# A graph network kernel on one core: the low fp16 part in one subtraction, and the evacuation of a window placed ahead of the next one-hot tiles

### Which function is being tuned?

```python
def _L0_gnn_ref(h, relvectors, w_ih, w_hh, b_ih, b_hh, edge_src, edge_dst, edge_rel):
    msg = h[edge_src] + relvectors[edge_rel]
    red = jax.ops.segment_sum(msg, edge_dst, num_segments=h.shape[0])
    return _gru_cell(red, h, w_ih, w_hh, b_ih, b_hh)
...
def _L1_gnn_ref(x, W, b, edge_index):
    xt = jnp.einsum('ni,oi->no', x, W) + b
    out = jax.ops.segment_sum(xt[src], tgt, num_segments=num_nodes)
    deg = jax.ops.segment_sum(jnp.ones_like(tgt, dtype=x.dtype), tgt, num_segments=num_nodes)
    return out / (deg + 1.0)[:, None]
...
x = x + _L0_gnn_ref(_layernorm(x), ..., src, dst, edge_type_16)
x = x + _L0_ffn_ref(_layernorm(x)[None], ...)[0]
x = x + _L1_gnn_ref(_layernorm(x), L1_gnn_W, L1_gnn_b, edge_index)
x = x + _L1_ffn_ref(_layernorm(x)[None], ...)[0]
```

### What does the change do?

The low part is written by VectorE's subtraction itself, in fp16 and at the scale of the high part; the pass of ScalarE that multiplied it by 2048 and rounded it, the tile between them and its semaphore are gone, and the evacuations no longer divide the low sums by 2048. In layer 0 (`with_types`) VectorE now evacuates window t before it builds the early one-hot tiles (at most eight blocks) of window t + 1; the order in the second graph layer stays.

```diff
@@ table 1, VectorE
-                            dve.wait_ge(s_hi, 2 * g + half + 1)
-                            dve.wait_ge(s_lo, TURN_CREDIT + 2 * g - 2)
-                            nc.vector.tensor_tensor(rest_[:, half, 0:k, :], h4_[:, lo:lo + k, :],
-                                                    part_[:, lo:lo + k, 0:D], ALU.subtract).then_inc(s_r1, 1)
+                            dve.wait_ge(s_hi, TURN_CREDIT + 2 * g + half + 1)
+                            nc.vector.tensor_tensor(part_[:, lo:lo + k, D:2 * D], h4_[:, lo:lo + k, :],
+                                                    part_[:, lo:lo + k, 0:D], ALU.subtract).then_inc(s_lo, 1)
@@ table 1, ScalarE
-                    def low():
-                        for half, lo, k in halves(w):
-                            act.wait_ge(s_r1, 2 * g + half + 1)
-                            nc.scalar.activation(part_[:, lo:lo + k, D:2 * D], rest_[:, half, 0:k, :], ACT.Copy,
-                                                 scale=SCALE).then_inc(s_lo, 1)
@@ act_d5
-            for half, lo, k in halves(w):
-                act.wait_ge(S["r1_done"], CREDIT + 2 * g + half + 1)
-                nc.scalar.activation(part[:, lo:lo + k, D:2 * D], rest[:, half, 0:k, :], ACT.Copy,
-                                     scale=SCALE).then_inc(S["lo_done"], per_half(w))
@@ dve_d5
-                dve.wait_ge(S["lo_done"], CREDIT + 2 * g)
-                nc.vector.tensor_tensor(rest[:, half, 0:k, :], h4[:, lo:lo + k, :],
-                                        part[:, lo:lo + k, 0:D], ALU.subtract).then_inc(S["r1_done"], per_half(w))
+                nc.vector.tensor_tensor(part[:, lo:lo + k, D:2 * D], h4[:, lo:lo + k, :],
+                                        part[:, lo:lo + k, 0:D], ALU.subtract).then_inc(S["lo_done"], per_half(w))
@@ evacuate1
-            sum_chain[0].link(nc.vector.tensor_scalar(red4[:, i, 0:D], sums[:, D:2 * D], 1.0 / SCALE, None, ALU.mult))
+            sum_chain[0].link(nc.vector.tensor_copy(red4[:, i, 0:D], sums[:, D:2 * D]))
@@ dve_gather
                 dve_onehots(dve, q, t, True)
+                if q.with_types:
+                    evacuate(dve, g, i)
                 if i < GW - 1 or isinstance(t, int):
                     dve_onehots(dve, q, t + 1, False)
                 else:
                     with dve.If(t + 1 < NT):
                         dve_onehots(dve, q, narrow(t + 1, 0, NT - 1), False)
-                evacuate(dve, g, i)
+                if not q.with_types:
+                    evacuate(dve, g, i)
@@ evacuate2
-            sum_chain[0].link(nc.vector.tensor_scalar(total_, sums[:, D:2 * D], 1.0 / SCALE, inv_deg[:, ds(t, 1)],
-                                                   ALU.mult, ALU.mult))
+            sum_chain[0].link(nc.vector.tensor_scalar(total_, sums[:, D:2 * D], inv_deg[:, ds(t, 1)], None, ALU.mult))
```

More of the change, by code:

```diff
@@ L220, in program @@
         part = sb("part", [P, GW, PARTS * D], F16, layer0)
-        rest = sb("rest", [P, 2, 2, D], F32, layer0)
         def wt(name, shape):
@@ L275, in program @@
         is_high, is_low = (sb(f"is_{n}", [G_ROWS, 1], F32, setup) for n in ("high", "low"))
-        turns = [(stats, mean_var, stdev, rstd, h4, part, rest),
+        turns = [(stats, mean_var, stdev, rstd, h4, part),
                  (sb("stats_b", [P, GW, 6], F32, setup), sb("mean_var_b", [P, GW, 2], F32, setup),
                   sb("stdev_b", [P, GW], F32, setup), sb("rstd_b", [P, GW], F32, setup),
-                  h4_in, sb("part_b", [P, GW, PARTS * D], F16, setup),
-                  sb("rest_b", [P, 2, 2, D], F32, setup))]
+                  h4_in, sb("part_b", [P, GW, PARTS * D], F16, setup))]
         def table1_groups(eng, stages):
@@ L313, in program @@
         s_hi = sem("s_hi")
-        s_r1 = sem("s_r1")
         s_lo = sem("s_lo")
@@ L415, in stages @@
                 def stages(g, w, buffers):
-                    _, mean_var_, stdev_, _, h4_, part_, rest_ = buffers
+                    _, mean_var_, stdev_, _, h4_, part_ = buffers
                     def high():
@@ L423, in high @@
                                                  ACT.Copy).then_inc(s_hi, 1)
-                    def low():
-                        for half, lo, k in halves(w):
-                            act.wait_ge(s_r1, 2 * g + half + 1)
-                            nc.scalar.activation(part_[:, lo:lo + k, D:2 * D], rest_[:, half, 0:k, :], ACT.Copy,
-                                                 scale=SCALE).then_inc(s_lo, 1)
-                    return [lambda: ln_sqrt(act, s_var, s_std, g, w, mean_var_, stdev_, True), high, low]
+                    return [lambda: ln_sqrt(act, s_var, s_std, g, w, mean_var_, stdev_, True), high]
                 act.wait_ge(loads_done, 16 * n)
@@ L448, in _ @@
                 act.sem_inc(s_lo, TURN_CREDIT)
+                act.sem_inc(s_hi, TURN_CREDIT)
                 table1_groups(act, stages)
@@ L616, in stages @@
                 def stages(g, w, buffers):
-                    stats_, mean_var_, stdev_, rstd_, h4_, part_, rest_ = buffers
+                    stats_, mean_var_, stdev_, rstd_, h4_, part_ = buffers
                     def variance():
@@ L627, in normalise @@
                         nc.vector.tensor_scalar(ln_rstd[:, ds(g * GW, w)], rstd_[:, 0:w], 1.0 / SCALE, None, ALU.mult)
-                        dve.wait_ge(s_lo, TURN_CREDIT + 2 * g - 2)
+                        dve.wait_ge(s_hi, TURN_CREDIT + 2 * g - 2)
                         ln_apply(g * GW, w, h4_, mean_var_, rstd_).then_inc(s_h, 1)
@@ L858, in program @@
                  "lg_ready ex_ready mm_ready em_ready gates_ready gT_ps gT_sb spread_ps gated l3_ps x2_var x2_std "
-                 "h2_ready hi_done r1_done lo_done table2_out").split()
+                 "h2_ready hi_done lo_done table2_out").split()
         S = {n: sem("d_" + n) for n in names}
@@ L1279, in _ @@
                 sum_chain[0] = Chain(dve, "g1_sum_chain", 1)
-                dve.sem_inc(S["r1_done"], CREDIT)
                 for at in (G_ONE, G_AGAIN + E0):
```

### What did one profiled run look like?

The page is one execution under the profiler, slowest core; times in us unless marked ns, Lnnn a source line. Parts: engine busy times, 40 slices in busy tenths (PEclk is TensorE's granted clock), DMA queues, the critical chain, the costliest instruction groups (busy, mean ns, idle before and its releaser), DMA issues. The chain is left out here.

```text
span 3594.1 us, 51175 instructions
## 1 busy us (share of the span) xinstructions
PE 2375.6 (66%) x12252; PEld 1636.3 (46%) x12253; DVE 1572.9 (44%) x4082; ACT 777.8 (22%) x1371; POOL 1838.2 (51%) x2042
## 2 busy tenths in 40 slices
PE   1135566777876777777334455667767699999992
PEld 1013234444544444444111122333333599999992
DVE  5512333345344444443212234445566455455445
ACT  1200012122222222223100000000101244444440
POOL 0376766555444433330477777777765244444440
PEclk7555577787887888888555566666777799999996
DMA  5333323222122212110333333333333222212216
GB/s 134 101 104 91 104 85 90 76 78 73 55 72 65 62 50 59 52 49 12 95 105 103 104 105 108 107 106 112 113 97 94 78 66 67 65 44 66 65 44 225
DMA packets 157878, 303.64 MB, mean 84 GB/s; under 512 B 47334, under 2 KB 91785, under 8 KB 157721
## 3 DMA queue, kind: packets, MB, share of 16 engines
q0 software_dynamic: 85984, 234.74, 22.5%
q1 hardware_dynamic: 40876, 36.11, 3.3%
q10 hardware_dynamic: 30860, 31.40, 2.7%
HBM read 261.73 MB, written 40.39 MB: 84 GB/s over the span
## 5 line engine op out<-in xcount | busy, mean ns | idle before, releaser
L728 POOL DMA_INDIRECT rows<-table,srcT x1568 | 1536.1, 980 | 984.1 <-PE bank L791 485.5
L788 PE MATMUL bank<-rows,onehot 128*128 x1952 | 724.6, 496 | 663.7 <-POOLq L721 605.8
L788 PEld LDWEIGHTS bank<-rows,onehot 128*128 x1952 | 225.2, 115 | 1072.5 <-issue 973.4
L754 DVE SCALAR_TENSOR_TENSOR onehot<-iota_row,tbase,dstT 128x512 f16 x488 | 366.9, 753 | 739.6 <-PE bank L788 268.8
L1744 PE MATMUL bank<-xe_high,W_high 128*128 128x256 f32 x864 | 252.5, 292 | 30.3 <-DVE xe_low L1822 30.0
L1794 ACT ACTIVATE hid<-bank,b 128x256 f32<-128x256 f32 x432 | 181.7, 472 | 347.4 <-PE bank L1746 347.4
L1830 DVE TENSOR_TENSOR hid_low<-hid,hid_high 128x512 fp32r<-128x512 f32 x216 | 149.7, 693 | 235.4 <-ACT hid_high L1798 235.4
L1745 PE MATMUL bank<-xe_low,W_high 128*128 128x256 f32 x864 | 250.5, 290 | 0.0
L1746 PE MATMUL bank<-xe_high,W_low 128*128 128x256 f32 x864 | 250.3, 290 | 0.0
L1744 PE MATMUL bank<-W_high,hid_high 128*128 128x256 f32 x864 | 248.3, 287 | 0.0
L1746 PE MATMUL bank<-W_high,hid_low 128*128 128x256 f32 x864 | 243.7, 282 | 0.0
(11 more groups left out here) (346 smaller groups left out, 3868.7 us busy)
## 6 DMA issues: line engine op xcount, KB each, us to landing
rows<-table,srcT POOLq DMA_INDIRECT x1568, 2.8
W<-in_L_ffn_W_dram SPq DMA_DIRECT2D x14, 1024.0 KB, 7.7
y<-results ACTq DMA_DIRECT2D x12, 1024.0 KB, 9.8
x_res<-in_x_dram SPq DMA_DIRECT2D x1, 6144.0 KB, 40.7
table<-part ACTq DMA_DIRECT2D x12, 512.0 KB
normal<-xn ACTq DMA_DIRECT2D x12, 512.0 KB, 3.3
out_dram<-x_res SPq DMA_DIRECT2D x12, 512.0 KB
table<-part SPq DMA_DIRECT2D x6, 512.0 KB, 2.9
```

The lines of the kernel that those rows point to most:

```text
L728: nc.gpsimd.indirect_dma_start(out=rows[:, k % (M * U), :], out_offset=None, in_=q.table, in_offset=bass.IndirectOffsetOnAxis(srcT[:, k:k ...
L754: last = nc.vector.scalar_tensor_tensor(onehot[:, ds(slot, U), :], iota_row[:, :].unsqueeze(1).to_broadcast([P, U, P]), base, dstT[:, ds(k ...
L788: last = nc.tensor.matmul(sums[:, :], hot, ring_rows[:, ds(row0 + s * PARTS * D, PARTS * D)], start=False, stop=False, skip_group_check=True)
```

### How fast was the old version?

| | before |
|---|---|
| time, median of 3 runs | 3595.51 us |
| lowest and highest | 3590.92, 3595.66 us |
| the profiled execution's own time, its span | 3595.71, 3594.1 us |
| TensorE busy | 2375.6 us (66%) |
| VectorE busy | 1572.9 us (44%) |
| ScalarE busy | 777.8 us (22%) |
| GpSimd busy | 1838.2 us (51%) |
| one-hot tiles, line 754, x488 | 366.9 us, 753 ns each |
| gathers, line 728, x1568 | 1536.1 us, 980 ns each |

### What was predicted before the run?

The prediction took VectorE to pace the table loop and its order in layer 0 to decide. It summed 31 + 1 - 21, about 11 us less, to 3585 us, range 3560 to 3612.

### Did it help?

New time over old: 1.0181, so slower.

| | before | after |
|---|---|---|
| time, median of 8 runs | 3595.59 us | 3662.07 us |
| lowest and highest | 3590.21, 3605.24 us | 3658.34, 3664.40 us |
| ratio, after to before | | 1.0181, 95% interval 1.0169 to 1.0193 |
| span of the profiled execution | 3594.1 us | 3662.6 us |
| TensorE's mean granted clock | 0.757 | 0.745 |

The change makes the kernel 66.5 us slower, 1.8%. Nearly all of it has been lost when layer 0's last window ends: 61.3 us by the traces, at 1704.4 us of the span instead of 1643.1.

What follows compares the result with a forecast made beforehand.

Steps and rivals of the forecast that it cites:

- gain of 31 us in the later groups: Layer 0's later groups: less TensorE idle time from the earlier evacuation, 3.5 us in each of 9 groups, about 31 us.
- 1 us elsewhere: Table loop, paced by VectorE: dropping ScalarE's rescaling pass saves only 1 us, for its tail.
- loss of 21 us in the early ones: Layer 0's three early groups: tiles and issue time now precede VectorE's GRU work; TensorE waits about 7 us in each.
- the early step d4: Early groups of layer 0: the prediction does not name this step and books no separate loss for it.
- TensorE's idle time ahead of the second window would go: Later groups: TensorE's 8.36 us of idle time before the next window mostly turns into a wait for VectorE's next step.
- moving 3.5 us forward: Later groups: the evacuation moves about 3.5 us forward (1089.02 to 1092.56), with VectorE's work before its next step unchanged in sum.
- 1.5 us as a net gain at the second window: Later groups, second window: 1.5 us of the 3.5 us gain counted for each of 9 groups.
- The microsecond a group: Later groups: 1 us gained where the evacuation overlaps VectorE's 2.72 to 3.43 us of issue time on registers.
- The 1 us a group ahead of the GRU products: Later groups: 1 us a group gained ahead of the GRU products, part of the 3.5 us.
- this idle time would turn into a wait for the next piece of VectorE's work: Later groups: most of TensorE's idle time, 4.25 us before the sums' transposes, becomes a wait for VectorE's next step.
- VectorE paces the table loop: Table loop: VectorE keeps its subtraction and sets the pace, so only 1 us is gained, for its tail.
- The way to the other side that the prediction named: Layer 0: VectorE's unchanged chain swallows later gains, early groups lose 21 us, giving 3615 us; chance of slower 0.25.

### Why was the prediction wrong?

I forecast 3585 us, 11 us faster, as a gain of 31 us in the later groups, 1 us elsewhere and a loss of 21 us in the early ones. Measured were 3662.07 us, 66.5 us slower. Two steps failed: the gain of 31 us in the later groups, which was a loss of 18.6 us, and the early step d4, which stood in the forecast at nothing and lost 22.1 us.

**The main cause** is the new place of the evacuation in VectorE's order, and it loses in two ways. With only the new way to write the low part, and the old order, the kernel took 3598.69 us against 3598.80. With the new order only for the windows ahead of steps d4 and d1 it lost 36.1 us, and with it only ahead of d2 and d3 28.8 us.

**First way: tiles in front of VectorE's part of the next step.** In the early groups (windows 1 to 16), whose windows are long, VectorE used to build the next window's tiles while the present window ran, and only the evacuation stood between the window's end and its part of the next step. Now it waits idle for the end (8.43 us in the group at 612 us), evacuates, has 2.12 us of issue time and builds six blocks of tiles, so that its part of d4 begins 10.4 us after the evacuation; TensorE waits 5.37 us for it, and the gathers stand for 7.85 us with a full ring. *The step of the prediction that this concerns was right ahead of d1 and left d4 out.* I counted 7 us ahead of d1 in each of three groups, 21 us; by the starts of the windows it was 7.9, 3.7 and 6.1 us, 17.7 together. At nothing stood the same delay ahead of d4, 22.1 us in four steps, less 6.8 us that the windows behind them gave back, and ahead of window 1, 6.5 us. I gave no reason for leaving d4 out, and the trace of before spoke against it: in the same group GpSimd already waited 0.92 us for the first block that TensorE freed after d4, so that its ring was full by then and a later TensorE could only make the gathers stand. Not all of it is waiting: of the 17.7 us, TensorE's idle time accounts for 11.6, and the rest is the same products at a granted clock of 0.86 instead of 0.95.

**Second way: the later groups gain ahead of one window and lose more behind it.** *That the later groups would gain 31 us failed as a step.* The forecast was right that TensorE's idle time ahead of the second window would go: over windows 17 to 48 that gap shrank by 40.4 us. All of it came back, and more. The second windows took 16.8 us longer, and d3, with the wait ahead of it, 40.6 us longer.

- The second window began earlier, but the first of its one-hot tiles now came behind the evacuation. In each of the eight late ones TensorE waited 1.9 to 2.1 us for that tile inside the window, 16.1 us in sum, which before the change it never did. That is most of what these windows lost; in the one at 1032 us a wait of 3.45 us for gathered rows came on top.
- d3 begins when VectorE has written `h`, and the change takes almost nothing off VectorE's way there. From its last GRU instruction to `h` it took 14.9 us in both kernels in the group at 1500 us, and 14.6 to 15.5 against 14.8 to 15.7 in the last six groups. TensorE, done early with the window, waited 21.3 us in total ahead of d3 in seven late groups, against 1.4 us before.
- I read the evacuation as moving 3.5 us forward, the time of the tiles. In the group at 1500 us it moved 5.5 us, from 6.09 to 0.61 us after VectorE's last GRU instruction, since most of the issue time went behind it too, and the gap ahead of the second window shrank by as much. Of this I booked 1.5 us as a net gain at the second window, and by the two waits above nothing of it was left.
- The microsecond a group that I booked for an evacuation running under VectorE's register work was not there: the 3.43 us of issue ahead of the tiles became 0.61 us of idle time ahead of the evacuation and 2.71 us behind it, 3.32 us together.
- The 1 us a group ahead of the GRU products was not there either: the late d1 steps took 248.9 us against 246.3 before. TensorE's wait for the sums ahead of their transposes fell from 43.6 to 2.8 us in these eight steps, and its waits for the low parts, which had been nothing, came to 42.5 us. That this idle time would turn into a wait for the next piece of VectorE's work was said in the forecast; that 1 us of it would be kept was not so.
- I had not thought of the clock. Before the change TensorE went from the window straight into d3 and did it at a granted clock of 0.91 in the group at 1500 us. After it, with 3.57 us idle in front, the clock was 0.75 and d3 took 23.2 us for 19.9. With twelve products of zeros in that idle time, and nothing else altered, the clock was 0.91 again, the step took 19.8 us, and the whole kernel 3649.29 us, 13 to 16 us less than with the change alone. In seven late groups the step itself took 138.7 us before, 158.9 after and 140.4 with the zeros; so some 20 us of the loss are the clock in d3. The Trainium skill, "TensorE: Matmul & The Clock Gate", section "What's actually happening", says that "the default state is throttled, and activity releases the throttle"; with 0.91 against 0.75 for the same products, and 0.91 again with more activity ahead of them, the traces agree.

**What held.** Dropping ScalarE's rescaling pass was worth nothing that can be measured: ratio 1.0001 (0.9991 to 1.0010), in which the 1 us of the forecast may hide. VectorE paces the table loop: it works there with no gap over 0.2 us, its subtraction took 1.29 us for two with either output, and a turn of two groups took 9.8 us in both traces. The Trainium skill, "VectorE: DVE Perf Modes", section "The perf-mode tier table (the rule you actually need)", gives `tensor_tensor` on fp32 the plain rate; that the fp16 output changed nothing fits that.

**The way to the other side that the prediction named**, the gains of the later groups swallowed by VectorE's unchanged chain, was what happened in kind. Its 3615 us were too low, since the early loss was larger than 21 us (the kernel was 42.7 us behind after window 16), and since the later groups did not end at zero: they lost 18.6 us more (61.3 us behind after window 48).

What stays open: the two traced executions differ by 68.5 us in span, and 7.2 us of these lie behind the last window of layer 0. With runs of one kernel that lie up to 15 us apart (3590.21 to 3605.24), I make nothing of them. The clock in the early steps d1 was not tested by itself. And the clock's share in the full change is measured only through the added products, which take 4.3 to 4.7 us themselves in the groups where TensorE did not idle ahead of d3.

### What carries over to other kernels?

An engine in program order pays for an item at the place where it stands, so before two items are swapped, ask of each consumer when it needs which: work that can be done while the engine would wait (the next tiles) belongs ahead of the wait, unless the engine comes late to it in any case. An idle gap that goes from one consumer is a gain only if the producer's chain to the next consumer has become shorter too; if it has not, the gap moves, and where it lands in front of TensorE's densest stretch it costs more than it did. Before a delay is put at nothing because a prefetch ring lies behind it, read in the trace how long the ring still had to run when its consumer came back. And look into the stretch that is to start earlier: what its first instruction waits for may have moved behind it, as the first tile did here.

### What did the runs show of the hardware that was not expected?

- Where idle time of the same sum stands decides what it costs. Before the change TensorE idled 7.03 us ahead of a short window, ran its products without a wait (5.66 of 5.90 us busy, granted clock 0.63), went from there into d3, and d3 had a clock of 0.91; after it the idle time was 1.54 us ahead of the window, 2.8 us in three gaps inside it and 3.57 us ahead of d3, 7.9 us in sum, and d3 had 0.75.
- The idle time need not stand right ahead of the step. Ahead of window 23 both kernels went from the window into d3 without a wait, but d3 took 22.5 us after the change and 19.8 before; the window in front of it, begun earlier, had become thinner (TensorE busy for 7.09 of 13.0 us, with waits of 2.12 us for the first tile and 3.45 us for gathered rows, where it was busy for 7.74 of 8.2 us before, with 34 products both times), and d3's granted clock was 0.77 for 0.91. The time windows of d3, before and after:

```profile
1001.90:1021.70 19.80, 18.63 (x62) 8.93 (x63) 4.83 (x14) 6.58 (x10) 9.29 (x10) 0.91 0.23 70
```

```profile
1044.80:1067.30 22.50, 21.32 (x63) 11.45 (x61) 4.95 (x14) 6.58 (x10) 8.53 (x9) 0.77 0.20 58
```

- Products of zeros raise the clock as well: twelve of them in fp16, 2.75 us in the idle time ahead of d3, brought its granted clock from 0.75 to 0.91 and its time from 23.2 to 19.8 us.
